# Two loops written out, and four PSUM banks for the first query products of a four-stage attention and experts kernel

### Which function is being tuned?

```python
x = x + _L0_xattn_ref(_layernorm(x), ctx, ctx, ...)   # 16 heads of 8, keys and values from the context
x = x + _L0_ffn_ref(_layernorm(x), ...)               # latent causal attention, 16 heads of 8, then 1 of 4 experts
x = x + _L1_xattn_ref(_layernorm(x), ctx, ...)        # 8 heads of 64
x = x + _L1_ffn_ref(_layernorm(x), ...)               # the best 2 of 8 experts, exact gelu

# _L1_xattn_ref
q = (x @ Wq).reshape(b, n, HEADS, DIM_HEAD).transpose(0, 2, 1, 3)
scores = jnp.einsum('bhnd,bhmd->bhnm', q, k) * scale
out = jnp.einsum('bhnm,bhmd->bhnd', jax.nn.softmax(scores, axis=-1), v)
return out.transpose(0, 2, 1, 3).reshape(b, n, HIDDEN) @ Wo + bo
# _L0_ffn_ref, its second half
top = jnp.argmax(x @ gate_w.T + gate_b, axis=-1)
h = relu(x @ W1[e].T + b1[e]);  y = h @ W2[e].T + b2[e]     # of the expert e = top
```

### Which lines change?

The loops of stage a and of the first experts' tiles are written out, group by group and tile by tile. In wide attention the four query products of the first group go to four different PSUM tensors, so they need no wait for the one before; the transposes of the second group's rows, and two of the additions of the experts' output, come after them.

```diff
         def walk(engine, a, m, begin, step, finish):
             begin()
-            groups(engine, lambda g, p, nxt, nxt2: [step(a, g, p, b, nxt, nxt2) for b in range(GB)])
+            straight(engine, lambda g, p, nxt, nxt2: [step(a, g, p, b, nxt, nxt2) for b in range(GB)])
...
-            groups(sp, lambda g, p, nxt, nxt2: group(a, g, p, nxt, nxt2), 4)
+            straight(sp, lambda g, p, nxt, nxt2: group(a, g, p, nxt, nxt2), 4)
...
+        first_banks = [pP[:, :TG], pY[:, :TG], pO[:].rearrange("p k t -> p (k t)"),
+                       pW[:, :HB].rearrange("p h t -> p (h t)")]
+
+        def query_bank(g, b):
+            return first_banks[b] if is_first(g) else pP[:, :TG]
...
             def project(g, b):
-                wait(pe, evac, use(g, b))
+                if not is_first(g):
+                    wait(pe, evac, use(g, b))
                 pe.wait_ge(x_lo, lin(g, 1, 1))
-                product(pe, pP[:, :TG], W.of("w_q", b * P, P),
+                product(pe, query_bank(g, b), W.of("w_q", b * P, P),
...
             def begin():                                   # TensorE
                 turn_rows((None, 0))
-                project((None, 0), 0)
+                for b in range(HB):
+                    project((None, 0), b)
                 turn_rows((None, 1))
-                for b in range(1, HB):
-                    project((None, 0), b)
...
             def begin():                                   # ScalarE
                 rows_hi((None, 0))
-                part((None, 0), 0, 0)
+                for b in range(HB):
+                    part((None, 0), 0, b)
                 rows_hi((None, 1))
-                for b in range(1, HB):
-                    part((None, 0), 0, b)
...
                 norm_rows((None, 1))                       # VectorE
-                part((None, 0), 0, 0)
+                for b in range(HB):
+                    part((None, 0), 0, b)
                 rows_lo((None, 1))
-                for b in range(1, HB):
-                    part((None, 0), 0, b)
-                add_early(2)
-                add_early(3)
...
                 take_max(g, b)
+                if is_first(g) and b == 0:
+                    add_early(2)
+                    add_early(3)
...
         def tiles(engine, body, bring=None):               # the first experts
-            some(None, 0, RING)
-            with engine.Fori(1, whole - 1, 1) as i:
-                some(i, 0, RING)
-            for first in range((whole - 1) * RING, K, RING):
-                some(None, first, min(RING, K - first))
+            for first in range(0, K, RING):
+                count = min(RING, K - first)
+                more = min(count + 1, K - first)
+                values = entries(engine, bring, (None, first), more) if bring is not None else None
                 for n in range(count):
-                    k = (i, first + n)
...
+                    k, nxt = (None, first + n), first + n + 1 < K
+                    body(k, values and values[n], values[n + 1] if values and nxt else None, nxt, first + n + 2 < K)
```

More of the change, by code:

```diff
@@ L1641, in part @@
                 act.wait_ge(used, use(g, b) + 1)
-                act.activation(Qh[:, p, b, :], pP[:, :TG], ACT.Copy, scale=Q_SCALE).then_inc(hi_made, 1)
+                act.activation(Qh[:, p, b, :], query_bank(g, b), ACT.Copy, scale=Q_SCALE).then_inc(hi_made, 1)
             def rows_hi(g):
@@ L1755, in part @@
                 dve.wait_ge(hi_made, use(g, b) + 1)
-                dve.scalar_tensor_tensor(Ql[:, p, b, :], pP[:, :TG], Q_SCALE, Qh[:, p, b, :], ALU.mult,
+                dve.scalar_tensor_tensor(Ql[:, p, b, :], query_bank(g, b), Q_SCALE, Qh[:, p, b, :], ALU.mult,
                                          ALU.subtract).then_inc(evac, 1)
@@ L2039, in tiles @@
         def tiles(engine, body, bring=None):
[L2042 to L2046, removed]
+            for first in range(0, K, RING):
+                count = min(RING, K - first)
+                more = min(count + 1, K - first)
+                values = entries(engine, bring, (None, first), more) if bring is not None else None
                 for n in range(count):
-                    k = (i, first + n)
-                    nxt, nxt2 = (True, True) if i is not None else (first + n + 1 < K, first + n + 2 < K)
-                    body(k, values and values[n], values[n + 1] if values and nxt else None, nxt, nxt2)
-            some(None, 0, RING)
-            with engine.Fori(1, whole - 1, 1) as i:
-                some(i, 0, RING)
-            for first in range((whole - 1) * RING, K, RING):
-                some(None, first, min(RING, K - first))
+                    k, nxt = (None, first + n), first + n + 1 < K
+                    body(k, values and values[n], values[n + 1] if values and nxt else None, nxt, first + n + 2 < K)
         def entries(engine, tensor, k, count):
```

### What did one profiled run look like?

One profiled execution on the slowest core, in us unless ns is written; L12 is line 12 of the kernel. 1 busy time (PEld: TensorE's weight loads), 2 busy tenths in 40 slices (PEclk: granted clock), 3 DMA queues, 4 the chain that ended last, 5 costly groups with the idle time before them and its releaser, 6 DMA issues. The chain is left out here.

```text
span 1743.7 us, 61269 instructions
## 1 busy us (share of the span) xinstructions
PE 1453.5 (83%) x22193; PEld 1095.3 (63%) x22194; DVE 1325.3 (76%) x3723; ACT 1180.9 (68%) x3016; POOL 744.8 (43%) x784
## 2 busy tenths in 40 slices
PE   3999999989999999996885995788888874999990
PEld 1666666656666666664444783566666663888880
DVE  4887887889999999974764564688888885776765
ACT  2666666655655655656775994899998972887870
POOL 1000000033333333312774554236677765777770
PEclk9999999999999999998997997899999996999995
DMA  3222222101101101101554223323333312243318
GB/s 93 69 62 62 60 60 60 45 28 37 39 22 37 39 22 37 38 20 68 214 214 132 78 73 92 93 84 103 107 109 103 97 50 58 79 117 106 91 58 289
DMA packets 127594, 141.54 MB, mean 81 GB/s; under 512 B 19251, under 2 KB 112182, under 8 KB 124880
## 3 DMA queue, kind: packets, MB, share of 16 engines
q1 hardware_dynamic: 105424, 108.12, 20.6%
q0 software_dynamic: 12928, 25.60, 4.4%
q10 hardware_dynamic: 8992, 4.47, 0.9%
HBM read 63.62 MB, written 53.14 MB: 67 GB/s over the span
## 5 line engine op out<-in xcount | busy, mean ns | idle before, releaser
L543 ACT ACTIVATE n_PT<-n_pS 77x1024 f32<-77x1024 f32 (+1 forms) x256 | 260.7, 1018 | 103.6 <-PE n_pS L458 101.0
L659 DVE TENSOR_REDUCE n_mx<-n_pM 128x8 f32<-128x616 f32 (+1 forms) x256 | 256.9, 1004 | 5.5 <-PE n_pM L429 4.3
L1653 ACT ACTIVATE w_weights<-w_pS,w_ng 128x77 f32<-128x77 f32 x512 | 158.2, 350 | 27.4 <-DVE w_ng L1765 27.2
L2735 POOL DMA_INDIRECT e_back<-e_out_rows,e_G x142 | 158.1, 1114 | 43.3 <-issue 42.7
L1284 POOL DMA_INDIRECT e_rows<-re_R,re_index x128 | 132.8, 1038 | 67.7 <-issue 52.5
L2756 DVE TENSOR_TENSOR e_gl<-e_g,e_gh 128x512 f16<-128x512 f32 x142 | 98.4, 693 | 55.3 <-ACT e_g L2711 48.3
L470 PE MATMUL n_pV<-n_PT,V 77*9 77x128 f32 (+1 forms) x4096 | 135.8, 273 | 0.0
L711 POOL TENSOR_SCALAR a_var<-a_aggr 128x4 f32<-128x4 f32 x16 | 3.1, 193 | 290.5 <-DVE a_aggr L583 290.5
L1876 POOL TENSOR_TENSOR w_weights<-w_weights,w_rec 128x616 f32<-128x616 f32 x64 | 78.1, 1220 | 99.1 <-DVE w_rec L1770 98.4
L1653 ACT ACTIVATION_READ_ACCUMULATOR w_weights<-w_pS,w_ng 128x1 f32 x512 | 119.1, 233 | 0.0
L458 PE MATMUL n_pS<-n_mT,sel 64*77 64x128 f16 (+1 forms) x2048 | 105.8, 219 | 8.3 <-DVE n_mT L671 7.0
(11 more groups left out here) (359 smaller groups left out, 5195.9 us busy)
## 6 DMA issues: line engine op xcount, KB each, us to landing
e_G<-e_rows SPq DMA_DIRECT2D x106, 132.0 KB, 2.3
w_keys<-e_key_stage SPq DMA_DIRECT2D x16, 616.0 KB, 3.3
w_K<-w_keys SPq DMA_DIRECT2D x16, 616.0 KB, 5.0
Qs<-n_qh SPq DMA_DIRECT2D x128, 64.0 KB, 2.1
e_B<-e_back SPq DMA_DIRECT2D x16, 512.0 KB, 6.9
w_values<-e_G SPq DMA_DIRECT2D x8, 616.0 KB
w_values<-e_out_rows SPq DMA_DIRECT2D x8, 616.0 KB
SH<-w_values SPq DMA_DIRECT2D x8, 616.0 KB
```

The source lines that it names most:

```text
L543: act.activation(PT[:NK, b % 2, 8 * half:8 * half + 8, :], pS[:NK, :, :], ACT.Exp, scale=float(1.0 / np.sqrt(HD))).then_inc(exp_done, 1)
L659: dve.tensor_reduce(out=mx[:, 8 * half:8 * half + 8], in_=pM[:, :, :NK], op=ALU.max, axis=AX.X).then_inc(m_max, 1)
L1653: ac = act.activation(weights[:, b % 2, n, :], pS[:, n // HB, n % HB, :KC], ACT.Exp, bias=ng[:, b % 2, n:n + 1], scale=-1.0, accum_out=sum ...
L2735: pool.indirect_dma_start(out=back, out_offset=bass.IndirectOffsetOnAxis(ap=G[:, r, s, D:D + 1].bitcast(I32), axis=0), in_=out_rows[:, r, ...
```

### How long did it take before?

| | before |
|---|---|
| three runs, us | 1749.87, 1746.37, 1740.25 |
| median, us | 1746.37 |
| the profiled execution, us | 1745.88 |
| its span in the profile, us | 1743.7 |
| mean granted TensorE clock, of full speed | 0.952 |
| TensorE busy | 83% |
| VectorE busy | 76% |
| ScalarE busy | 68% |

### What was predicted before the run?

Narrow attention was taken as bound by TensorE and its neighbours at one pace per group. Gains of 8 (stage a), 4.5 (first experts) and 4 us (wide attention) summed to 16.5 us, giving 1730 us, range 1721 to 1741.

### Did it help?

New time over old: 0.9895, so faster.

| | before | after |
|---|---|---|
| median, us | 1745.67 (4 runs, 1740.25 to 1749.87) | 1727.16 (4 runs, 1725.21 to 1728.51) |
| ratio to before | 1 | 0.9895, 95% interval 0.9878 to 0.9912 |
| span of the profiled execution, us | 1743.7 | 1726.2 |
| mean granted TensorE clock | 0.952 | 0.952 |

A forecast was written before the change was run, and what follows sets the result against it.

The forecast's parts named there:

- Looped groups of narrow attention: In narrow attention (stage a), ten looped groups each lose 0.8 us to run-time addresses; written out they give back 8 us.
- The experts' written-out tiles: In the first experts, writing out the tile loop gives back 4 to 5 us; table reads stay, about 1 us each.
- the 6.9 us: In the first experts, the excess of 18 tiles: 66.13 us against 59.2 us at the written-out pace.
- A bank for each of the four products: At wide attention's start, the last residue ends 7.3 us after the first product instead of 11.45 us: about 4 us saved.
- The two moved additions: In wide attention, they leave the gap before the first maximum, worth a few tenths of a us.
- The gains add: Across the three places, each stage ends before the next begins, so 8 + 4.5 + 4 = 16.5 us.
- The other side: In TensorE-bound stretches, two more low-clock slices cost about 13 us each, giving 1756 us; chance of slower 0.04.

### Why was the prediction right, and where a term of it missed?

The prediction was 1730 us, 16.5 us below the time before; 1727.2 us were measured, 18.5 us below. The main cause is that three costs on the path went away: what an attention stage paid for being looped, by its code the register work (7.7 us), the turn and the entry of a loop over expert tiles (2.8 to 4.4 us), and a chain of products through one PSUM bank (4.8 us up to the first score, 4.6 to 6.2 us up to the first residual).

*Looped groups of narrow attention cost 0.8 us more each, ten of them, for addresses worked out at run time and not for the jump.* This held: the ten groups took 204.8 us instead of 212.4 us, at about the 20.46 us of the groups that were never looped. That the excess is register work is argued from the code, since the profile does not count register instructions. Where the cost sits was left open by the prediction, and the runs give it in two halves. With the loop on TensorE alone the stage lost 3.7 us, with the loop on all engines but TensorE 4.0 us, 7.7 us together. The jump showed no cost with two groups in the body. With four groups to a turn in place of two, TensorE stood still for 3.35 us at the one turn back, and the stage ended 12.4 us later than without a loop; some 6 us of that are eight looped groups at about 0.8 us, and the rest is the turn and the low clock after it.

*The experts' written-out tiles give back 4 to 5 us of the 6.9 us, with the reading of the table every eight tiles left at about 1 us each time.* The two traces show 4.4 us, and each of the three readings left costs 0.7 to 0.9 us, for which the prediction had named no row. But with this loop alone put back, only 2.8 us were lost. In the trace of the kernel before, TensorE idled 1.40 us at the loop's turn and the granted clock then fell to 0.80 for the next stretch; with the loop put back it idled 1.25 us and the clock stayed at 1.00. The two tiles around the turn took 10.2 us with the fall and 8.6 us without it, so about 1.6 us of the term went with a fall of the clock that need not come each time: part of this term's good fit is luck.

*A bank for each of the four products lets them follow one another at most 1.5 us apart and saves about 4 us.* This is the step that was mis-sized. The products came 1.25 to 1.28 us apart, and the first score 4.8 us sooner. Then the closely packed products did what the sum had no term for: the granted clock left 0.50 within the second 4 us, where before it stayed there for 20 us. It fell once more, to 0.57, some 12 us after the first product, so the gain past the first score was not steady: the first residual came 6.2 us sooner here, and 4.6 to 6.1 us sooner in four further kernels with four banks. With one bank put back, and the new order and the moved additions kept, the first score again took 11.50 us and the first residual 31.9 us instead of 23.9 us.

*The two moved additions are worth a few tenths.* Not shown: with them moved but one bank, the first residual came 1.9 us later after the first product than in the kernel before, but traces with four banks differ by 1.6 us among themselves, and the order of the work had changed too. What the additions do beside four banks was not tried.

*The gains add.* Nearly: the lead of 7.7 us after stage a was 6.1 us at the first experts' tiles. Between these two points the kernel before took 612.3 us, the changed one 613.9 us, and the five others 612.1 to 616.7 us. About 1.0 us of the loss does not look like chance: the passage from stage a to the latent stage took 52.4 us instead of 51.4 us, with a granted clock of 0.87 in 8 us of it where it was 1.00 before. The two other kernels with stage a written out on every engine show it too (52.5 and 52.0 us, 0.88), while the three with a loop in it took 51.5 to 51.8 us, one of them with a fall of the clock as well. What makes the clock fall there is not shown; the remaining 0.6 us is within what varies.

*The other side: two more slices of the page at a low clock.* Nothing of this size happened. The mean granted clock was 0.952 before and after; it fell for some 3 us at the passage to the latent stage, where about 1.0 us was lost, and rose sooner at the begin of wide attention.

### What carries over to other kernels?

Compare a looped group with one of the same kernel that is written out: where all looped groups are slower by the same amount, look for register work in the looped code; here it was shared by the engines, and the cost went entirely only with the code written out on all of them. A loop's body should not grow without need: here the turn back of four groups cost a standstill of 3.35 us and that of two showed no cost. Where products at the start of a stage wait on one bank, price the clock as well as the wait, but count on the wait: with the products packed closely the clock rose here some 5 us after the first of them instead of 21 us, and it fell once more 12 us after the first.

### What did the runs show of the hardware that was not expected?

- A loop's turn on TensorE showed no cost with two groups of narrow attention in its body and 3.35 us of standstill with four; the granted clock was 0.50 in the 5.6 us after that standstill.
- The same product of three passes on the same operands took 0.26 us with register addresses and 0.17 us with fixed ones.
- After an idle time of 1.40 us TensorE's clock fell in one execution, after 1.25 us at the same place of the code it did not in another.
- At the passage from stage a to the latent stage the granted clock fell to 0.50 for some 3 us in the changed kernel and stayed at 1.00 in the kernel before, with the same idle times of TensorE just ahead of it (1.10 and 1.03 us after, 1.09 and 1.03 us before).
